# Causal masks off TensorE in two state-space layers, a first norm from one set of moments, and a context layer whose matrices are made earlier

### What does this kernel compute?

```python
def step0(h, ins):                      # first layer: 48 heads of 64, state 128, 256 steps
    x_t, B_t, C_t, dt_t = ins
    h = exp(A * dt_t)[..., None, None] * h + B_t[..., :, None] * x_t[..., None, :]
    return h, einsum('bhnp,bhn->bhp', h, C_t) + D_param[None, :, None] * x_t

def context(features, ctx, Wq, bq, Wk, bk):
    q = ctx @ Wq.T + bq
    k = ctx @ Wk.T + bk
    att = softmax(einsum('bnd,bmd->bnm', q, k), axis=-1)      # of ctx alone
    return einsum('bln,bmn->blm', features, att)

def step3(states, inp):                 # last layer: 32 heads of 64, state 64
    xt, bt, ct, dec = inp
    states = states * dec[:, :, None, None] + xt[..., None] * bt[:, :, None, :]
    return states, einsum('bhpn,bhn->bhp', states, ct) + xt * D

n = layernorm(x)
n = n * rsqrt(mean(n * n) + 1e-5) * norm_w
z, xc, B, C, dt = split(n @ in_proj_w.T)
y = scan(step0, silu(conv(xc)), B, C, softplus(dt + dt_bias))
x = x + layernorm(x) + (rms(y) * silu(z)) @ out_proj_w.T
x = x + context(layernorm(x), ctx_1024, ...)
...                                     # mixture of experts, the rest of layers 0 to 2
x = x + (layernorm(y3 * silu(z3)) * gamma + beta) @ W_out.T   # y3 = scan(step3, ...)
...
```

### What was edited?

In both state-space layers the products that add the mask are gone. In the first, ScalarE takes Relu of the negated log decays into SBUF and then Exp of the negated result, and the mask is laid once per batch on the matrix of C times B. In the last, VectorE takes the minimum of the log decays and the mask in PSUM, in two operations a unit. The first norm works out both of its factors from one set of moments, the load of x comes in two halves with semaphores, the input weights in chunks, and the residual gets its normalised part from VectorE inside the layer. The attention matrices of the context layer are made in the last iterations of the first layer, and the norm of the context layer multiplies them itself.

```diff
-def normalize(nc, g, loads=(), rms=False, early=None, ones_in=()):
+def normalize_rms(nc, g, loads, late, ones_in, residual):
...
             def _(sp):
+                sp.dma_start(norm_w[:, :], g["in"]["norm_w"]).then_inc(loaded, 16)
+                for to, of, sem in late[:2]:
+                    sp.dma_start(to, of).then_inc(sem, 16)
                 for to, of in loads:
+                    sp.dma_start(to, of).then_inc(loaded, 16)
+                for to, of, sem in late[2:]:
+                    sp.dma_start(to, of).then_inc(sem, 16)
+                sp.wait_ge(loaded, 16 * (1 + len(loads)))
...
+                for n in range(2):
+                    dve.wait_ge(root, n + 1)
+                    v, r = var[:, n, :], y[:, n, 0, :]
...
+                    if n == 0:
+                        first = y[:, 0, 1, :]
+                        link(nc.vector.tensor_tensor(w[:, 0, :], mv[:, :, 1], first, ALU.mult))
+                        link(nc.vector.tensor_tensor(w[:, 1, :], w[:, 0, :], first, ALU.mult))
+                        nc.vector.tensor_scalar(var[:, 1, :], w[:, 1, :], LN_EPS, None, ALU.add).then_inc(var_ready, 1)
...
+def normalize(nc, g, loads=(), early=None, ones_in=(), mix=None):
...
+                if mix is not None:
+                    for b in range(B):
+                        dve.wait_ge(mixed, b + 1)
+                        now = res[:, ST * b:ST * (b + 1), :]
+                        nc.vector.tensor_tensor(now, now, pt[:, b, 0, :].rearrange("p (t d) -> p t d", t=ST), ALU.add)
...
+                if mix is not None:
+                    for b in range(B):
...
+                        for t in range(ST):
+                            for n in range(KT):
+                                last = nc.tensor.matmul(pt[:, b, 0, t * D:(t + 1) * D], xT[:, n, b, t * P:(t + 1) * P],
+                                                        mix[:, b, n, :], start=(n == 0), stop=(n == KT - 1))
+                        last.then_inc(mixed, 1)
...
 def mamba2_stream(nc, g, w_in, w_out, h0, chan, heads, pick, rowsL, rowsR, w_sems, residual):
+        def mix_at(n, lag):
+            i = n - (U + 1) - lag
+            return i if 0 <= i < B else None
...
                 for n in range(FIRST, END):
+                    if n == FIRST:
+                        pe.wait_ge(w_sems[0], 16 * 3)
+                    for c in range(1, len(L0_CHUNKS)):
+                        if n == L0_CHUNKS[c][0]:
+                            pe.wait_ge(w_sems[c], 16 * 2)
...
-                            pe.wait_ge(dec_done, u)
+                            pe.wait_ge(clipped, u)
                             pe.wait_ge(ec_done, u)
                             pe.wait_ge(hc_done, u)
...
                         two = slice(64 * (j % 2), 64 * (j % 2) + 35)
                         nc.tensor.matmul(ph[:, 0:S], pick[two, :], right[two, j // 2, :], start=True, stop=True)
-                        for out, lhs, rhs in pairs:
-                            last = nc.tensor.matmul(out[:, 0:SC].rearrange("p (n c) -> p n c", c=P)[:, 0:3:2, :],
-                                                    identb[:, :], maskT[:, None, :].broadcast_to([P, 2, P]),
-                                                    start=False, stop=True)
-                        last.then_inc(pd_done, 1)
...
+                    i = mix_at(n, 0)
+                    if i is not None:
...
+                        for k in range(2):
+                            last = nc.tensor.matmul(pp[:, k * S:(k + 1) * S], mix_w[:, k, :], ctxT[:, i, :], start=True,
+                                                    stop=True)
+                        last.then_inc(qk_proj, 1)
+                    i = mix_at(n, 1)
...
+                    i = mix_at(n, 2)
...
-                        nc.scalar.activation(dec[:, u % 2, :, :], pd[:, :, 0:SC], ACT.Exp).then_inc(dec_done, 1)
+                        nc.scalar.activation(dec[:, u % 2, :, :], pd[:, :, 0:SC], ACT.Relu, scale=-1.0
+                                             ).then_inc(clipped, 1)
                         act.wait_ge(ph_done, u + 1)
                         nc.scalar.activation(ec[:, u % 2, :], ph[:, 0:S], ACT.Exp).then_inc(ec_done, 1)
+                        act.wait_ge(clipped, u + 1)
+                        nc.scalar.activation(dec[:, u % 2, :, :], dec[:, u % 2, :, :], ACT.Exp, scale=-1.0
+                                             ).then_inc(dec_done, 1)
...
+                for t in range(NT):
+                    last = nc.vector.tensor_scalar(res[:, t, :], res[:, t, :], residual[:, 0, t:t + 1],
+                                                   residual[:, 1, t:t + 1], ALU.mult, ALU.add)
...
+                        dve.wait_ge(dec_done, v + 1)
                         if jv == 0:
                             dve.wait_ge(pt_read, m3_ready(bv))
+                            now = m3[:, bv % 2, :].rearrange("p (n c) -> p n c", c=P)[:, 0:3:2, :]
+                            link(nc.vector.scalar_tensor_tensor(
+                                out=now, in0=maskT[:, None, :].broadcast_to([P, 2, P]), scalar=-1.0, in1=now,
+                                op0=ALU.is_ge, op1=ALU.mult))
...
 def context_mix(nc, g):
+    normalize(nc, g, mix=g["attT"])
...
 def mamba3_heads(nc, g, name, m):
-                        log_decays(nc, [pd[:, e, 0:SC] for e in range(2)], rowsL, rowsR, (2 * j, 2 * j + 1), L3_G,
-                                   identb, maskT).then_inc(diff_done, 1)
+                        log_decays(nc, [pd[:, e, 0:SC] for e in range(2)], rowsL, rowsR, (2 * j, 2 * j + 1),
+                                   L3_G).then_inc(diff_done, 1)
...
-                    act.wait_ge(diff_done, j + 1)
+                    act.wait_ge(masked, 2 * j + 2)
...
                     if j < L3_J:
+                        dve.wait_ge(diff_done, j + 1)
+                        for e in range(2):
+                            now = pd[:, e, 0:SC].rearrange("p (n c) -> p n c", c=P)[:, 0:3:2, :]
+                            nc.vector.tensor_tensor(now, now, maskT[:, None, :].broadcast_to([P, 2, P]),
+                                                    ALU.min).then_inc(masked, 1)
                         dve.wait_ge(sig_done, j + 1)
```

More of the change, by code:

```diff
@@ L41 @@
 SEM_MOE = 240
+SEM_START = 246
+SEM_CHUNK = 252
 class Stage:
@@ L95, in newton_rsqrt @@
     link(nc.vector.tensor_tensor(y, y, t, ALU.mult))
-def normalize(nc, g, loads=(), rms=False, early=None, ones_in=()):
-    if not rms:
-        return normalize_by_halves(nc, g, loads, early, ones_in)
+def normalize_rms(nc, g, loads, late, ones_in, residual):
     res, xn, xT = g["res"], g["xn"], g["xT"]
+    H = NT // 2
     with Stage(nc, f"ln{g['stage']}") as st:
@@ L109, in normalize @@
         mv = st.sbuf("mv", [P, NT, 2])
[L110 to L119, removed]
+        var = st.sbuf("var", [P, 2, NT])
+        logv = st.sbuf("logv", [P, 2, NT])
+        y = st.sbuf("y", [P, 2, 2, NT])
+        w = st.sbuf("w", [P, 2, NT])
+        norm_w = st.sbuf("norm_w", [P, KT])
+        pt = st.psum("pt", [P, B, KT, 512])
+        (loaded, v_chain, var_ready, log_done, root, xn_ready, transposed) = st.sem(
+            "loaded", "v_chain", "var_ready", "log_done", "root", "xn_ready", "transposed")
         with st.block() as block:
@@ L154, in _ @@
-                factors(res, 1, LN_EPS, False)
+                nc.vector.memset(ones_in[0], 1.0)
+                for h in range(2):
+                    dve.wait_ge(g["x_in"][h], 16)
+                    for t in range(h * H, (h + 1) * H):
+                        last = nc.vector.bn_stats(stats[:, t, :], res[:, t, :])
+                link(last)
+                for t in range(NT):
+                    last = nc.vector.bn_aggr(mv[:, t, :], stats[:, t, :])
+                link(last)
+                nc.vector.tensor_scalar(var[:, 0, :], mv[:, :, 1], LN_EPS, None, ALU.add).then_inc(var_ready, 1)
@@ L155, in _ @@
                 for t in range(NT):
-                    nc.vector.tensor_scalar(xn[:, t, :], res[:, t, :], mv[:, t, 0:1], rstd[:, t:t + 1],
+                    nc.vector.tensor_scalar(xn[:, t, :], res[:, t, :], mv[:, t, 0:1], y[:, 1, 0, t:t + 1],
                                             ALU.subtract, ALU.mult).then_inc(xn_ready, 1)
[L158 to L164, removed]
@@ L165, in _ @@
-                for b in range(B):
-                    dve.wait_ge(transposed, b + 1)
[L167 to L173, removed]
+                dve.wait_ge(loaded, 16 * (1 + len(loads)))
@@ L175, in _ @@
+                for b in range(0, B, 2):
+                    dve.wait_ge(transposed, b + 1)
+                    for k in range(KT):
+                        nc.vector.tensor_scalar(xT[:, k, b, :], pt[:, b, k, 0:S], norm_w[:, k:k + 1], None, ALU.mult)
+            @block.gpsimd
+            def _(pool):
+                for to in ones_in[2:]:
+                    nc.gpsimd.memset(to, 1.0)
             @block.scalar
@@ L177, in _ @@
```

(149 more changed lines are left out.)

158 lines of the change are left out of this document (35 added, 123 removed).

### Where does the old version spend its time?

How to read it: one execution, slowest core, us unless ns; L and a number is a source line. 1 busy time by engine, 2 the same in 40 slices (tenths; PEclk the granted TensorE clock), 3 DMA queues, 4 the chain that set the end, 5 groups by cost and what they waited for, 6 DMA issues and landing times. The chain is left out here.

```text
span 2535.2 us, 35114 instructions
## 1 busy us (share of the span) xinstructions
PE 2045.8 (81%) x11641; PEld 1329.4 (52%) x11657; DVE 1725.2 (68%) x3778; ACT 1306.5 (52%) x2539; POOL 421.0 (17%) x591
## 2 busy tenths in 40 slices
PE   4999999986676676775877796496999999967978
PEld 3676767664333333552654353364766666633545
DVE  5887888774999998745886783764525253467834
ACT  4666666654898987354333365523433333352641
POOL 1332333321111110102531000201101010110000
PEclk9999999997777866796877698598999999986989
DMA  5000000002111101403301200050000000033000
GB/s 203 1 3 1 3 1 3 1 11 89 44 57 57 57 1 34 140 5 69 67 7 45 74 3 18 22 219 2 1 2 0 2 0 2 1 89 85 20 36 17
DMA packets 60207, 94.55 MB, mean 37 GB/s; under 512 B 9275, under 2 KB 47755, under 8 KB 57463
## 3 DMA queue, kind: packets, MB, share of 16 engines
q1 hardware_dynamic: 56780, 87.81, 11.3%
q0 software_dynamic: 1728, 4.22, 0.7%
q10 hardware_dynamic: 1536, 0.49, 0.1%
HBM read 80.53 MB, written 10.49 MB: 36 GB/s over the span
## 5 line engine op out<-in xcount | busy, mean ns | idle before, releaser
L1235 DVE SCALAR_TENSOR_TENSOR moe_acc<-moee_eo,moe_wsel,moe_acc 128x256 f32<-128x256 bf16 x512 | 226.6, 515 | 0.6
L762 DVE SCALAR_TENSOR_TENSOR l_acc<-l_px,l0w_chan,l_acc 128x253 f32<-128x253 f32 (+2 forms) x288 | 137.7, 478 | 98.2 <-POOL l_acc L730 97.6
L1140 PE MATMUL moee_po<-moee_db,moee_hb 96*128 96x256 bf16 (+1 forms) x768 | 135.8, 345 | 23.5 <-ACT moee_eo L1167 18.5
L1167 ACT CAST moee_eo<-moee_po 128x512 bf16<-128x512 f32 x256 | 133.1, 595 | 38.7 <-PE moee_po L1140 36.8
L1125 PE MATMUL moee_pu<-moe_xb,moee_wb 128*128 128x512 bf16 x192 | 70.8, 508 | 78.8 <-DVE moee_ub L1224 78.8
L1140 PEld LDWEIGHTS moee_po<-moee_db,moee_hb 96*128 96x128 bf16 (+1 forms) x768 | 91.4, 121 | 74.2 <-ACT moee_eo L1167 23.9
L3019 DVE SCALAR_TENSOR_TENSOR l3b_sz<-l3b_sig,l3b_pz 128x256 f32<-128x256 f32 x48 | 20.2, 422 | 144.5 <-ACT l3b_sig L2997 144.5
L351 PE MATMUL ln_pt<-ident,xn 128*128 128x128 f32 x176 | 40.6, 424 | 94.7 <-DVE xn L282 94.7
L1669 ACT ACTIVATE l3xa_ex<-l3xa_pS 128x512 f32<-128x512 f32 x128 | 74.0, 605 | 75.4 <-PE l3xa_pS L1582 71.0
L502 PE MATMUL l_pz<-xT,l0w_w_in 128*128 128x256 f32 x384 | 110.4, 411 | 2.4 <-DVE l_sz L801 2.4
L1669 ACT ACTIVATE l2a_ex<-l2a_pS 128x512 f32<-128x512 f32 x128 | 74.0, 605 | 71.9 <-PE l2a_pS L1582 67.3
(11 more groups left out here) (617 smaller groups left out, 5552.2 us busy)
## 6 DMA issues: line engine op xcount, KB each, us to landing
moe_wf<-in_moe_up SPq DMA_DIRECT2D x48, 256.0 KB, 3.1
l3w_w_in<-in_l_w_in SPq DMA_DIRECT2D x1, 8224.0 KB, 26.4
m1b_bc<-bc_rows SPq DMA_DIRECT2D x16, 512.0 KB, 6.4
l0w_w_in<-in_l_w_in SPq DMA_DIRECT2D x1, 6448.0 KB
moe_df<-in_moe_down SPq DMA_DIRECT2D x48, 128.0 KB, 3.2
l_qs<-parts_q SPq DMA_DIRECT2D x36, 128.0 KB
l0w_w_out<-in_l_w_out SPq DMA_DIRECT2D x1, 3072.0 KB
parts_q<-l_pieces SPq DMA_DIRECT2D x16, 192.0 KB, 2.5
```

The costliest lines, as they stand in the source:

```text
L762: nc.vector.scalar_tensor_tensor(out=a, in0=px[:, 0:S - (L0_CONV - 1 - c)], scalar=w, in1=a, op0=ALU.mult, op1=ALU.add).then_inc(tap_done, 1)
L1140: last = nc.tensor.matmul(po[:, t, :], hb[rows, j % H, t * P:(t + 1) * P], db[rows, j % H, :], start=(n == 0), stop=(n == len(parts) - 1))
L1167: nc.scalar.copy(eo[:, e % 2, 2 * q:2 * q + 2, :], po[:, 2 * q:2 * q + 2, :]).then_inc(o_read, 1)
L1235: last = nc.vector.scalar_tensor_tensor(out=acc[:, t, :], in0=eo[:, e % 2, t, :], scalar=wsel[:, t, e:e + 1], in1=acc[:, t, :], op0=ALU.mu ...
```

### How fast was the old version?

| what | number |
|---|---|
| median of three runs | 2530.12 us |
| profiled execution, its own time and its span | 2537.09 us, 2535.2 us |
| TensorE, VectorE, ScalarE, GpSimd busy | 2045.8, 1725.2, 1306.5, 421.0 us |
| TensorE, VectorE, ScalarE busy in 300 to 450 us (first layer), granted clock | 147.29, 121.10, 94.79 us of 150, 1.00 |
| TensorE, VectorE, ScalarE busy in 2150 to 2200 us (last state-space layer), clock | 50.00, 26.39, 21.42 us of 50, 1.00 |
| first norm: begins, second moments begin, first product of the layer | 7.98, 18.40, 29.92 us |
| context layer: norm begins, matrices begin | 565.73, 575.13 us |

### What did the forecast say?

The prediction took TensorE to bound the first layer and summed first layer 18, last layer 9, start 11 and context layer net of drain 10 to 48 us: 2530 - 48 = 2482 us, range 2460 to 2508 us.

### Faster or slower?

Change in run time: -1.5%.

The changed kernel takes 2489.16 us (median of 4 runs, 2484.92 to 2494.77), the kernel before 2528.77 us in the same comparison (4 runs, 2517.93 to 2534.83): ratio 0.9849, 95% interval 0.9809 to 0.989, 39.6 us less. The forecast was 2482 us, with a range from 2460 to 2508 us. The profiled execution took 2491.93 us.

What follows compares the result with a forecast made beforehand.

Steps and rivals of the forecast that it cites:

- 27 us were counted for both layers: State-space layers without mask products: 18 us counted for the first layer and 9 us for the last.
- TensorE's queue sets the unit; what leaves it leaves the time: First layer: TensorE, busy 147.29 of each 150 us, bounds it; work leaving its queue saves time unless another engine becomes slower.
- The two products hold the queue for 0.22 us, so 96 units give 21 us: First layer: a unit's two mask products hold TensorE's queue for 0.22 us; removing them from 96 units gives 21 us.
- The second pass of ScalarE just fits: First layer: ScalarE's added pass, about 0.82 us a unit, fits its 0.94 us idle ahead of the gate's Tanh.
- the 3 us taken off for it: First layer: the queue was to give 21 us, but with ScalarE's second pass just fitting, 18 us were counted.
- the rival of 2567 us: First layer's second pass doesn't hide, units grow by 0.60 us, 58 us in all, last layer gives nothing; slower had 0.05.
- the forecast 18 us: First layer: gain counted for 96 units without mask products, with ScalarE's second pass just fitting.
- 9 us from the last layer, for the ring through the minimum nearly fills a unit: Last state-space layer: ring from VectorE's minimum to Exp, Tanh, gate and back nearly fills a unit; 9 us counted.
- the 14 us that the queue was to give: Last state-space layer: 64 units without mask products give up to 64 x 0.22 = 14 us of queue.
- About 11 us at the start: Start, first product at 29.92: the wait for all loads goes and second moments become few small operations; about 11 us.
- The context layer gives 20 us and the drain takes 10 us: Context layer: 27 us become about 7 us of mixing, 20 us less; matrices lengthen the first layer's drain by about 10 us.
- the net 10 us of the forecast: Context layer and first layer's drain together: 20 us less against about 10 us more, net 10 us.

### Why was the prediction right, and where it missed?

The time lies in the forecast range: 2489.16 us against 2482 us, from 2528.77 us before. The main cause is that 160 units of a stream that TensorE bounds lost two mask products each: with the masks put back alone the kernel took 2510.0 us, 20.8 us of the 39.6 us. A start that is 10.9 us shorter in the two profiles and a context layer that costs some 9 us less make up the rest. Most of the 7 us by which the forecast was too low lies with the masks: 27 us were counted for both layers, 20.8 us came.

- **"TensorE's queue sets the unit; what leaves it leaves the time": right in kind.** In the first layer TensorE is busy for 439.8 us of the 450 us from 60 to 510 us before and for 439.7 us after, and the units of both state-space layers got shorter by the same 0.13 us, although one paid with ScalarE's time and the other with VectorE's.
- **"The two products hold the queue for 0.22 us, so 96 units give 21 us": the term that was mis-sized.** They held it for 0.22 us, but under the second one the fp32 weights of the next product were loading, 0.11 us ahead of it. Without them the load starts together with its product, which takes 0.10 us longer. Net 0.13 us a unit, 12.5 us in the first layer and 8.3 us in the last. With one bf16 product of 256 columns put in at this place, 0.12 us of queue, the unit grew by 0.02 us only. It isn't that products of few rows hide no load: in the changed kernel weights of 6 rows load 0.11 us ahead behind products of 6 rows, while weights of 128 columns behind products of 128 rows and 64 columns start together with their product. The rows bear out that the load waits where the tile, rows by columns, changes; no run changed that alone. The Trainium skill ("TensorE: Matmul & The Clock Gate", section "Step-by-step: what each phase is for") says that the next tile's weights load while the present product runs, when the row groups don't conflict or the load goes to the background weight buffer. With the added product, which has the tile of the weights behind it, the trace agrees (load at 405.12 us, beside the added product, its own product at 405.24 us); in the changed kernel, behind the product of 35 rows, the load and its product both start at 402.36 us.
- **"The second pass of ScalarE just fits": right, but the 3 us taken off for it were wrong.** Its wait ahead of the Tanh fell from 90.1 to 9.5 us, and without the pass the unit stayed at 4.917 us. So the rival of 2567 us, a pass that doesn't hide, didn't come. Only 0.1 us a unit is left at this place, but ahead of the first step of the convolution ScalarE still waits 80.1 us, 0.8 us a unit, so how much longer the pass could have been isn't shown. The whole stretch from the first product to the last unit gained 15.1 us, nearer to the forecast 18 us than 12.5 us, and that is luck: three other kernels whose first layer has no masks took 512.1 to 514.4 us in it, not 507.0 us, with the same median unit.
- **"9 us from the last layer, for the ring through the minimum nearly fills a unit": the sum held, not the reason.** The units gained 64 x 0.13 = 8.3 us of the 14 us that the queue was to give, and what is missing is the weight load again: the gate's products behind the masks' place took 1.13 us instead of 1.03 us. VectorE still waits 120.5 us there (65.0 us ahead of the minimum and 55.5 us ahead of the gate) in 48 units, 2.5 us a unit. The stage gained 13.3 us, but with the masks back it was 4.4 us faster than before too: that part is not of the masks, and its cause stays open.
- **"About 11 us at the start": 10.9 us.** The small operations alone would not have given it. With the shorter norm but all weights awaited the first product came at 25.25 us, not at 19.02 us, so 6.2 us need the chunks.
- **"The context layer gives 20 us and the drain takes 10 us": 21.4 and 12.7 us.** With the old context layer put back the kernel took 2499.0 us, 9.8 us more, near the net 10 us of the forecast. The drain grew for the most part by TensorE's own products: with them it is busy for 19.8 of 26.5 us there, and with the old context layer put back for 10.6 of 14.2 us. Of the time that is gained, 4.0 us are busy time of TensorE, 35.0 us before and 31.0 us after in the drain and the context layer together; its granted clock was 0.78 in the context layer before and is 0.98 in the drain.
- **The sum.** The changed stretches gave 48.0 us in the two profiles, as the sum of the forecast, but that match is luck: the terms have errors of either sign, the profiled execution before took 8 us more than the median of its kernel, and the medians of the runs differ by 39.6 us, 28 to 48 us by the interval. Taken from the runs, the masks gave 20.8 us, the start 10.9 us and the context layer 8.7 to 9.8 us, 40 to 42 us in all.

### What carries over to other kernels?

A product's price in the queue is the time that the stream gets shorter without it, and that includes what loaded in its shadow: look at where the next weight load starts, before and behind it. Here two short bf16 products cost 0.13 us and not 0.22 us, and one of them is nearly free ahead of fp32 weights of the same tile. A place where the tile changes, as from 35 to 128 rows or from 64 to 128 columns, is where to look for a load that isn't hidden. Work that is moved into the drain of a pipeline is hidden only as far as something runs there: of 21.4 us that left the context layer, 12.7 us came back, most of it as products of TensorE, which had only 3.1 of 13.8 us idle in the drain before. Stretches of two single profiles can differ by 5 us with no change in the kernel; the median of many like units did not.

### What did the runs show of the hardware?

- In the first layer's units, before and after, a weight load of 128 columns took 189 to 192 ns in the median in fp32 (about 140 ns for the transposes), against 90 to 98 ns in bf16, with 6, 35 or 128 rows. The Trainium skill ("TensorE: Matmul & The Clock Gate", section "LDWEIGHTS (loading the stationary operand)") says about columns / 1.2 ns, whatever the rows, by which an estimate for 128 columns is 107 ns: that the rows hardly count agrees in bf16, the time of the fp32 load does not, and the measurement decides.
- The granted clock of the first layer's beginning differed between executions of kernels that are alike there. In windows of 20 us (TensorE, weight loads, VectorE, ScalarE, GpSimd busy; granted clock; DMA share and GB/s), the changed kernel had

```profile
20.00:40.00 20.00, 12.97 (x36) 8.11 (x34) 9.54 (x26) 9.47 (x19) 3.92 (x11) 0.81 0.86 341
```

and the kernel without the second pass of ScalarE

```profile
20.00:40.00 20.00, 13.50 (x33) 8.58 (x33) 9.75 (x26) 9.60 (x19) 3.74 (x11) 0.51 0.90 357
```

  At 0.51, next to the lower level of 1.2 GHz (0.50), 96 units spanned 493.2 us (transposes, first to last unit), at 0.81 it was 487.7 us, with a median of 4.917 us a unit in both. With the old context layer put back, 0.51 in that window, the stretch from the first product to the last unit was 512.1 us, against 507.0 us in the changed kernel, again at the same median. So some 5 us of a single profile go with the clock at the start, not with the kernel: units were compared by their median.
